# Zero rows behind row 511 of each expert's block written from 64 partitions with four rows each

**Profile.** One profiled execution on the slowest core, in us unless ns is written; L12 is line 12 of the kernel. 1 busy time (PEld: TensorE's weight loads), 2 busy tenths in 40 slices (PEclk: granted clock), 3 DMA queues, 4 the chain that ended last, 5 costly groups with the idle time before them and its releaser, 6 DMA issues.

```text
span 1148.9 us, 22794 instructions
## 1 busy us (share of the span) xinstructions
PE 1067.2 (93%) x5889; PEld 818.9 (71%) x5890; DVE 633.5 (55%) x1846; ACT 566.5 (49%) x1263; POOL 712.7 (62%) x634
## 2 busy tenths in 40 slices
PE   6999999499999999898999999999999999999981
PEld 5788888388888877785666666666666667666761
DVE  4788999499999973313333443332333343433297
ACT  5987888288888855322323333332332233332143
POOL 3223268278888787770736876764583875765586
PEclk9999999799999998998999999999999999999895
DMA  9999999993222223334969998996897998997655
GB/s 328 396 383 385 355 303 297 303 305 117 87 76 84 79 87 119 129 127 133 216 132 196 221 217 205 209 229 134 190 178 178 202 235 187 204 219 119 129 170 178
DMA packets 145765, 230.90 MB, mean 201 GB/s; under 512 B 16032, under 2 KB 114464, under 8 KB 145568
## 3 DMA queue, kind: packets, MB, share of 16 engines
q1 hardware_dynamic: 103872, 168.88, 46.3%
q0 software_dynamic: 41824, 61.21, 27.5%
HBM read 91.58 MB, written 138.44 MB: 200 GB/s over the span
## 4 chain that ended last, share of the span: by engine, by line
PE 68%; SPq 16%; DVE 4%; issue 4%; POOL 3%; DMA 2%; ACT 2%; DVEq 0%; POOLq 0%; ACTq 0%
PE bank L681 47%; SPq L382 16%; PE bank L977 8%; PE bank L684 6%; PE bank L982 6%; DMA x_rows<-we_all 1%; POOL x_rows L553 1%; PE bank L698 1%; DVE c_st L1328 1%; POOL c_rs L667 0%; PE bank L703 0%; DVE cacc L1625 0%; DVE fin L1634 0%; DVE acc L1352 0%; DMA yb<-y_rows 0%
## 5 line engine op out<-in xcount | busy, mean ns | idle before, releaser
L624 POOL DMA_INDIRECT y_rows<-eo,rowid x220 | 341.0, 1550 | 207.2 <-issue 94.8
L681 PE MATMUL bank<-xgT,we_all 128*128 128x384 f32 (+1 forms) x1104 | 299.5, 426 | 4.0 <-DVE xgT L1567 3.1
L553 POOL DMA_INDIRECT x_rows<-hx,slot_i x192 | 199.9, 1041 | 74.7 <-issue 53.9
L681 PEld LDWEIGHTS bank<-xgT,we_all 128*128 128x128 f32 x1104 | 176.6, 188 | 94.4 <-issue 8.4
L681 PE MATMUL bank<-xT,win 128*128 128x256 f32 x640 | 152.9, 387 | 0.1
L1576 DVE TENSOR_TENSOR hid<-sg,bank 128x512 f32<-128x512 f32 x64 | 44.0, 688 | 176.7 <-PE bank L681 176.7
L681 PEld LDWEIGHTS bank<-xT,win 128*128 128x128 f32 x640 | 119.0, 194 | 15.4 <-issue 0.8
L1279 ACT ACTIVATE eo<-bank,wrow 128x256 f32<-128x256 f32 x128 | 53.8, 471 | 135.6 <-PE bank L982 114.3
L1352 DVE SCALAR_TENSOR_TENSOR acc<-bank,convp,acc 128x253 f32<-128x253 f32 (+2 forms) x288 | 116.1, 471 | 3.8 <-ACT acc L1111 3.8
L977 PE MATMUL bank<-we_all,hid 128*128 128x256 f32 x440 | 106.3, 381 | 2.0 <-DVE eo L1597 2.0
L977 PEld LDWEIGHTS bank<-we_all,hid 128*128 128x128 f32 x440 | 83.9, 191 | 28.1 <-issue 2.4
(11 more groups left out here) (203 smaller groups left out, 1770.5 us busy)
## 6 DMA issues: line engine op xcount, KB each, us to landing
x_rows<-we_all SPq DMA_DIRECT2D x64, 642.0 KB, 19.3
xg<-x_rows SPq DMA_DIRECT2D x64, 481.5 KB
we_all<-in_we SPq DMA_DIRECT2D x64, 368.0 KB
x_rows<-we_all SPq DMA_DIRECT2D x64, 321.0 KB
y_rows<-we_all SPq DMA_DIRECT2D x2, 4864.0 KB, 36.4
we_all<-in_we SPq DMA_DIRECT2D x64, 128.0 KB
yb<-y_rows SPq DMA_DIRECT2D x32, 256.0 KB, 3.3
we<-in_we SPq DMA_DIRECT2D x128, 48.0 KB
```

What stands on the lines that cost most here:

```text
L553: pool.indirect_dma_start(x_rows, bass.IndirectOffsetOnAxis(ap=slot_i[f % HRING][:, k:k + 1], axis=0), hx[f % HRING][:, k // TOPK, :], Non ...
L624: pool.indirect_dma_start(y_rows[par], bass.IndirectOffsetOnAxis(ap=idx[:, j:j + 1], axis=0), src[:, j, :], None, bounds_check=YROWS - 1, ...
L681: return nc.tensor.matmul(out, lhsT, rhs, start=first, stop=last)
```

**Starting point.**

| what | value |
|---|---|
| time, median of 3 runs | 1141.92 us (1139.74 to 1142.72) |
| the profiled execution: its own time / its span | 1150.65 us / 1148.9 us |
| TensorE busy | 1067.2 us, 93% of the span |
| VectorE, ScalarE, GpSimd busy | 633.5 us, 566.5 us, 712.7 us |
| SyncE's queue (all direct transfers) | 103,872 packets, 168.88 MB, 46.3% of 16 engines' span |
| GpSimd's queue (scatters) | 41,824 packets, 61.21 MB, 27.5% |
| stores of rows 0 to 511 | 64 of 642.0 KB, median 19.3 us from issue to landing |
| stores of rows 512 to 767 | 64 of 321.0 KB |
| both stores of `y_rows` | 4864.0 KB each |

**Task.**

```python
x = x + _layernorm(_L0_attn_ref(_layernorm(x), ...))       # Mamba-2 mixer
# mixture of experts on h = _layernorm(x), N = 4096 tokens, E = 64, C = 768 rows for each expert
scores = softmax(h @ gate_w.T);  topk_w, topk_idx = top_k(scores, 6)
buf = zeros((E, C, D)).at[se, pos_c].add(where(valid, h[st], 0))
g, u = einsum('ecd,efd->ecf', buf, w_gate), einsum('ecd,efd->ecf', buf, w_up)
eo = einsum('ecf,edf->ecd', silu(g) * u, w_down)
y = zeros_like(h).at[st].add(eo[se, pos_c] * weights)
x = x + _layernorm(y + shared_swiglu(h))
```

**Modification.** The 64 stores of rows 512 to 767 keep their order, size, destination and semaphore. Each had 128 descriptors of two rows (2,568 bytes), one from every partition. Now each has 64 descriptors of four rows (5,136 bytes), from partitions 0 to 63 for even experts and from 64 to 127 for odd ones. The stores of rows 0 to 511 are only written differently in the source.

```diff
-            for at, j0, j1, done in ((0, 0, WIDE, st_x), (WR, WIDE, CAPT, st_far)):
-                for e in range(NE):
-                    first = 1 + e * CAP + at
-                    sp.dma_start(x_rows[first:first + (j1 - j0) * P].rearrange("(p j) c -> p j c", p=P),
-                                 blank[:, j0:j1]).then_inc(done, 16)
+            for e in range(NE):
+                sp.dma_start(x_rows[1 + e * CAP:1 + e * CAP + WR].rearrange("(p j) c -> p j c", p=P),
+                             blank[:, 0:WIDE]).then_inc(st_x, 16)
+            for e in range(NE):
+                half = e % 2 * (P // 2)
+                sp.dma_start(x_rows[1 + e * CAP + WR:1 + (e + 1) * CAP].rearrange("(p j) c -> p j c", p=P // 2),
+                             blank[half:half + P // 2, 0:WIDE]).then_inc(st_far, 16)
```

**Predicted.** The prediction took the landing of the blank-row stores, for which GpSimd waits before batch 2, to set the end. Stores taking 80 us instead of 68 us add 12 us, giving 1,154 us, range 1,124 to 1,176 us.

**Outcome.** Run time stayed within half a per cent, up by 0.30%.

The changed kernel takes 1143.11 us (median of 14 runs, 1141.52 to 1146.08). The kernel before took 1140.40 us beside it (14 runs, 1136.26 to 1142.74). The ratio is 1.0030, with a 95% interval from 1.0021 to 1.0038: slower by some 3 us.

A forecast was written before the change was run, and what follows sets the result against it.

The forecast's parts named there:

- the sign: Whole kernel: slower than before, at 1,154 us; chances 0.52 for slower, 0.10 for the same, 0.38 for faster.
- That the landing of these stores passes to the end one to one: GpSimd's wait before batch 2: landing earlier by up to 18.84 us, or later by any amount, moves the end nearly equally.
- That the late landing costs 18.84 us: Round of phase A holding GpSimd's 20.26 us wait: it lasts 43.30 us, others 24.46 us, so 18.84 us are lost.
- That descriptors of four rows are worth 14 us alone: Stores of rows 512 to 767: 54 us at 391 GB/s instead of 68 us at 310 GB/s, if length alone counts.
- That the stores would land 12 us later: The 64 changed stores: partial overlap of the halves in turn, 80 us, 12 us more than now, giving 1,154 us.
- two bounds: The 64 changed stores: 54 us if length alone counts (1,128 us), 108 us if each takes 1.68 us (1,182 us).
- The prediction's own rival: Changed stores: engines spread over both halves by themselves, full 14 us gained, 1,127 us; no own chance, faster had 0.38.

**Why the prediction had the sign right and the size wrong.**

**The main cause.** The change does two things that nearly cancel. Four rows to a descriptor, half as many descriptors, are faster, but each store reads one half of the partitions, 0 to 63 for even experts and 64 to 127 for odd ones (the halves in turn), and that takes the gain back. With the same 64 four-row descriptors read from partitions 32 to 95, which lie on both sides of the middle, the kernel took 1131.72 us against 1143.98 us (0.9894), and its stores moved 399 GB/s; as changed, with the halves in turn, it took 1143.11 us against 1140.40 us (1.0030) at 261 GB/s. Between these two only the place of the partitions differs. The five forms that read 64 partitions, by their rate before any scatter runs beside them (138 to 150 us of the span), and their time as a ratio to the kernel before:

| 64 partitions read | two rows to a descriptor | four rows to a descriptor |
|---|---|---|
| 32 to 95 in every store | 325 GB/s, ratio 0.9963 | 399 GB/s, ratio 0.9894 |
| halves in turn | 255 GB/s, ratio 1.0046 | 261 GB/s, ratio 1.0030 (the change) |
| 0 to 63 in every store | not run | 208 GB/s, ratio 1.0252 |

The DMA engines did not stand idle for it. SyncE's queue from 138 to 150 us with four rows to a descriptor, as packets (here descriptors), MB and share of 16 engines: partitions 32 to 95, the halves in turn, partitions 0 to 63.

```profile
q1 hardware_dynamic: 1167, 4.78, 101.9%
q1 hardware_dynamic: 755, 3.13, 91.7%
q1 hardware_dynamic: 603, 2.49, 92.4%
```

The engines stayed over 90% busy while they moved 35% and 48% fewer descriptors of equal length, so each descriptor took longer; that the work was only spread less evenly over the engines does not explain it.

The Trainium skill, "SBUF — State Buffer", "Door 1: The DMA port swizzle", puts partitions 0 to 63 on 8 of 16 ports and gives 8 ports an asymptote of some 218 GB/s; the trace agrees with 208 GB/s for partitions 0 to 63, and by the page's table of ports partitions 32 to 95 reach all 16, which agrees with 399 GB/s. That it is these ports which are shared is the page's account; the runs show the rates. The same page of the Trainium skill, "Can I just issue two DMAs to hit both halves?", says that two transfers gain 6%, and that only a transfer over all 128 partitions reaches every port. Here the measurement decides: 64 transfers in turn move 261 against 208 GB/s, and 64 partitions across the middle move as much as 128 do, 399 against 403 GB/s.

**That the landing of these stores passes to the end one to one: right.** GpSimd waits for the last of them before it scatters batch 2, and its round of phase A that holds the wait, less a normal round, moves with the time (the round is read from one execution of each kernel, the time is a median):

| kernel | excess of the round over a normal one | against the kernel before | median, against the kernel before beside it |
|---|---|---|---|
| before, profiled again | 12.0 us | | |
| partitions 32 to 95, four rows | 0.0 us | -12.0 us | -12.3 us |
| the change | 13.7 us | +1.6 us | +2.7 us |
| halves in turn, two rows | 17.0 us | +5.0 us | +4.5 us |
| partitions 0 to 63, four rows | 41.9 us | +29.9 us | +29.3 us |

The form with partitions 32 to 95 and two rows can't be set in this table: its round is 12.6 us over a normal one, its median 3.8 us under that of the kernel before, but it ran on another chip, where the kernel before was not profiled.

**That the late landing costs 18.84 us: too much.** This cost, the most that an earlier landing could win, was read from a profiled execution of 1150.65 us, 10 us above the median of the kernel before. In an execution of 1143.32 us the wait was 13.17 us and the cost 12.0 us. This was to be seen: the profiled execution's own time stood beside the median. A kernel that ends the wait can win 12 us there, and the form that ended it won 12.3 us.

**That descriptors of four rows are worth 14 us alone: nearly right.** The prediction set 68 us for the old stores at 310 GB/s, the rate of that long execution, against 54 us. The execution of 1143.32 us shows 330 GB/s, so 21.04 MB would take 64 us, against 53 us at 399 GB/s. The 11 us between are about all that was to be had, since the wait to be ended costs 12 us.

**That the stores would land 12 us later: the step that failed.** The prediction set 80 us for the changed stores, a guess between two bounds, against 68 us for the old ones, and passed the 12 us between them on to the landing that GpSimd waits for. The bounds stand (399 GB/s, and with one half alone 208 GB/s, about half of it), and so do the 80 us as far as they are a rate before any scatter: 21.04 MB at 261 GB/s are 81 us. By such rates the changed stores would even land 17 us later, since the old ones at 330 GB/s are 64 us. But in the two executions that can be set side by side (the kernel before at 1143.32 us, the changed one at 1145.56 us) the last store landed at 213.8 us in both. Last issue and time to landing, the kernel before and then the changed one:

```profile
200.94 12.88 DMA x_rows<-we_all
208.22 5.56 DMA x_rows<-we_all
```

So the term was no 12 us but close to nothing. The traces show two things that the sum left out. The first are the scatters of batches 0 and 1, which run beside the stores from 151 us on. SyncE's queue (the stores) and GpSimd's queue (the scatters) from 150 to 200 us, as packets, MB and share of 16 engines, the kernel before and then the changed one:

```profile
q1 hardware_dynamic: 5166, 11.79, 74.8%
q0 software_dynamic: 1076, 3.69, 23.3%
...
q1 hardware_dynamic: 2598, 10.65, 68.1%
q0 software_dynamic: 1085, 3.75, 24.8%
```

Beside nearly equal scatters the old stores fell from 330 to 236 GB/s, the changed ones only from 261 to 213 GB/s. The second is the end of the stores. Each store counts 16 times on its semaphore, 1,024 counts in all. In the kernel before all but the last ten had landed by 205.9 us, and these took until 213.8 us, while the queue already wrote `y_rows` from 204.3 us on. In the changed kernel the same two points are 212.5 us and 213.8 us. So the bulk of the changed stores landed 6.6 us later, and the last one, for which GpSimd waits, did not. The other traces agree: 5.8 to 8.5 us for the last ten counts in the four whose stores read both halves, 1.3 to 2.5 us in the three that read one half at a time. Why the last counts lag in the former was not followed.

The sign came out right, but the reason that was forecast for it, a later landing, does not show in these executions: as far as the runs tell, the sign was luck. The prediction's own rival, that the engines spread over both halves by themselves, fits in part (261 GB/s against 208 GB/s with one half alone), but not to the full 14 us and 1,127 us that it was given.

**What stays open.** The changed kernel is slower by 0.21% to 0.38% although, in the two executions set side by side, the stores land at the same moment. These two differ by 2.2 us, and 1.7 us of that lies in the round with the wait. TensorE's granted clock may have a part in it: in both, TensorE stands idle from about 210 us to 218.3 us and then works at the lower of its two levels, 1.2 GHz. The kernel before, then the changed one, by windows:

```profile
222.00:224.00 2.00, 2.00 (x6) 1.56 (x6) 1.94 (x5) 0.54 (x1) 1.83 (x2) 0.50 0.42 146
224.00:226.00 2.00, 2.00 (x15) 1.80 (x14) 0.49 (x4) 1.04 (x3) 1.39 (x3) 0.93 1.03 343
226.00:228.00 2.00, 2.00 (x19) 1.96 (x18) 1.84 (x6) 1.98 (x5) 1.70 (x2) 1.00 1.04 342
```

```profile
222.00:224.00 2.00, 2.00 (x6) 1.55 (x6) 1.93 (x5) 0.51 (x1) 1.83 (x2) 0.50 1.06 360
224.00:226.00 2.00, 2.00 (x9) 1.64 (x8) 0.45 (x4) 0.60 (x1) 1.39 (x3) 0.50 0.99 317
226.00:228.00 2.00, 2.00 (x16) 1.95 (x15) 0.86 (x2) 1.40 (x4) 1.70 (x2) 0.88 1.04 338
```

The changed kernel gets 2.4 GHz back some 2 us later, and issues 9 matmuls instead of 15 from 224 to 226 us. These are single executions; whether that holds on the median, or the stores land later on the median, was not measured. How the engines come to overlap on the two halves was not seen either, only the rate that results.

**What to carry to other kernels.**

When a transfer reads fewer than 128 partitions, it matters which: 64 partitions across the middle (32 to 95) moved 399 GB/s where one half moved 208 and the halves in turn 261. Before a gain from longer descriptors is counted, look at what else the new shape changes, and before a wait is priced, see whether the profiled execution lies near the median of its kernel. Rates taken before other transfers join do not give the landing: here they said 17 us later, and the last landing was at the same moment. A wait that one queue of stores sets is worth no more than it lasts: here 12 us, all of which the better choice of partitions won with the same long descriptors.

**What the runs showed of the hardware that was not expected.**

- Halves in turn are not as slow as one half alone, and far from both halves within a store: 261, 208 and 399 GB/s, with equal descriptors.
- Descriptors of 5,136 bytes went at 399 GB/s and those of 2,568 bytes at 325 GB/s when partitions 32 to 95 were read, but at 261 and 255 GB/s with the halves in turn, where the length hardly counts.
- While scatters ran beside them, two-row stores of all 128 partitions fell by 94 GB/s (330 to 236) and four-row stores with the halves in turn by 48 GB/s (261 to 213).
- The last ten of 1,024 counts of the stores landed 5.8 to 8.5 us after the others when a store read both halves, 1.3 to 2.5 us when it read one.
- The same kernel before had medians of 1140.40, 1143.98 and 1151.18 us in three sittings, the last on another chip than the second, differences larger than that of this change; ratios are within a sitting.
